# Raw rows copied SBUF to SBUF into the mixing layout, pair products turned on VectorE, dense layers by one tile

**Trace summary.** How to read it: one execution, slowest core, us unless ns; L and a number is a source line. 1 busy time by engine, 2 the same in 40 slices (tenths; PEclk the granted TensorE clock), 3 DMA queues, 4 the chain that set the end, 5 groups by cost and what they waited for, 6 DMA issues and landing times.

```text
span 632.3 us, 17060 instructions
## 1 busy us (share of the span) xinstructions
PE 522.8 (83%) x6867; PEld 414.2 (66%) x6867; DVE 370.8 (59%) x845; ACT 283.9 (45%) x774; POOL 400.9 (63%) x425
## 2 busy tenths in 40 slices
PE   3767653849589989979899959997999699999877
PEld 3764542638377877767587738785778577867665
DVE  5533391745738676738486826684577647774510
ACT  0511141434536555535466525554455446555422
POOL 6777777777777777777777777777777774000000
PEclk9857775878879999979899969998999899999999
DMA  6716173483756778666758673869386936463310
GB/s 187 224 27 133 28 145 33 91 141 44 160 59 134 106 133 110 140 79 132 102 114 119 137 97 46 181 82 160 45 174 63 186 46 145 58 155 61 41 35 2
DMA packets 146955, 65.66 MB, mean 104 GB/s; under 512 B 131309, under 2 KB 132333, under 8 KB 146877
## 3 DMA queue, kind: packets, MB, share of 16 engines
q1 hardware_dynamic: 133566, 50.92, 40.9%
q0 software_dynamic: 13312, 13.66, 16.6%
HBM read 41.99 MB, written 22.55 MB: 102 GB/s over the span
## 4 chain that ended last, share of the span: by engine, by line
POOL 59%; issue 20%; PE 11%; DMA 7%; ACT 2%; DVE 1%; SPq 0%; ACTq 0%; DVEq 0%
POOL e_sb L406 59%; PE pW L627 3%; DMA z_dram<-zs 3%; DMA zb<-z_dram 2%; DMA e_sb<-tbl,idx_all 1%; PE pY L581 1%; PE pM L562 1%; PE pA L664 1%; PE pZ L497 1%; PE pA L522 1%; PE pA L700 1%; DMA idx_all<-ids 1%; PE pA L535 1%; PE pA L601 0%; PE pY L575 0%
## 5 line engine op out<-in xcount | busy, mean ns | idle before, releaser
L406 POOL DMA_INDIRECT e_sb<-tbl,idx_all x416 | 399.9, 961 | 129.1 <-issue 126.4
L1229 DVE TENSOR_REDUCE ssq<-sq 128x16 f32<-128x512 f32 x128 | 81.9, 681 | 52.9 <-ACT sq L926 51.0
L926 ACT ACTIVATE sq<-pY 128x512 f32<-128x512 f32 x128 | 69.5, 595 | 53.0 <-PE pY L581 53.0
L1242 DVE TENSOR_TENSOR T<-pY,rstd 128x512 f32<-128x512 f32 x128 | 88.5, 692 | 4.4
L522 PE MATMUL pA<-ident,e_sb 128*128 128x128 f32 x208 | 38.4, 335 | 56.6 <-DMA e_sb<-tbl,idx_all 56.6
L562 PE MATMUL pM<-mixw,en_sb 104*128 104x128 f32 x512 | 75.0, 293 | 2.7 <-DMA en_sb<-e_dram 2.7
L562 PEld LDWEIGHTS pM<-mixw,en_sb 104*128 104x128 f32 x512 | 68.5, 204 | 12.4 <-issue 7.5
L522 PEld LDWEIGHTS pA<-ident,e_sb 128*128 128x128 f32 x208 | 30.7, 174 | 64.3 <-DMA e_sb<-tbl,idx_all 60.9
L497 PE MATMUL pZ<-T 128*32 128x34 f32 x4096 | 60.2, 201 | 14.2 <-DVE T L1242 14.0
L581 PE MATMUL pY<-m_sb,lhs 64*128 64x256 f32 x512 | 70.7, 391 | 0.0
L497 PEld LDWEIGHTS pZ<-T 128*32 128x32 f32 x4096 | 45.7, 112 | 37.6 <-DVE T L1242 20.3
(11 more groups left out here) (162 smaller groups left out, 673.4 us busy)
## 6 DMA issues: line engine op xcount, KB each, us to landing
e_dram<-es_sb SPq DMA_DIRECT2D x32, 416.0 KB
en_sb<-e_dram SPq DMA_DIRECT2D x32, 416.0 KB
z_dram<-zs SPq DMA_DIRECT2D x32, 272.0 KB
zb<-z_dram SPq DMA_DIRECT2D x16, 544.0 KB
e_sb<-tbl,idx_all POOLq DMA_INDIRECT x416, 2.5
dt_all<-dT SPq DMA_DIRECT2D x2, 1024.0 KB, 5.3
wl<-WlT SPq DMA_DIRECT2D x1, 1024.0 KB
w<-W SPq DMA_DIRECT2D x2, 512.0 KB
```

Of the source, the lines that this page charges most:

```text
L406: pool.indirect_dma_start(out=e_sb[v][:, n * D:(n + 1) * D], out_offset=None, in_=tables[n], in_offset=bass.IndirectOffsetOnAxis(ap=idx_al ...
L926: nc.scalar.activation(sq[:, h, :], pY[:, h, :], ACT.Square).then_inc(sq_ready, 1)
L1229: V.tensor_reduce(ssq[:, h, :], sq[:, h, :].rearrange("e (b p) -> e b p", p=P), X, ALU.add)\
L1242: V.tensor_tensor(T[:, GC * c + h:GC * (c + 1):2, :, 0:P], pY[:, h, :].rearrange("e (k j p) -> e k j p", j=J, p=P), rstd2[:, h, :].rearran ...
```

**Old kernel.**

| | before |
| --- | --- |
| time, median of 3 | 630.61 us (629.83 to 636.68) |
| profiled execution | 633.99 us, span 632.3 us |
| TensorE matmul busy | 522.8 us (83%) |
| VectorE busy | 370.8 us (59%) |
| ScalarE busy | 283.9 us (45%) |
| GpSimd busy | 400.9 us (63%) |
| DMA queue of SyncE | 133566 packets, 50.92 MB, 40.9% of 16 engines |
| DMA queue of the gathers | 13312 packets, 13.66 MB, 16.6% |
| mean granted TensorE clock | 0.908 of full speed |

**Task.**

```python
e = jnp.stack([tbl_0[ids[:, 0]], ..., tbl_25[ids[:, 25]]], axis=1)      # (2048, 26, 64)
x = layer_norm(dense_t @ Wd.T, gd, bd)
y = layer_norm(jnp.einsum('bnd,ed->bne', sparse_t, Ws), gs, bs)         # sparse_t is e
y = jnp.einsum('bne,pn->bep', y, Wsi)
y = layer_norm(y, gsi, bsi)
T = jnp.concatenate([x[:, None, :], jnp.swapaxes(y, 1, 2)], axis=1)     # (2048, 33, 128)
Z = jnp.einsum('bnd,bmd->bnm', T, T)
z = layer_norm(Z[:, TRIL_I, TRIL_J] @ Wl.T, gl, bl)[:, :384]            # the rest masked to 0
h = jnp.concatenate([z, r_dense_t], axis=1)
h = jnp.maximum(h @ W_top1 + b_top1, 0.0)
h = jnp.maximum(h @ W_top2 + b_top2, 0.0)
return h @ W_top3
```

**Modification.** The gathered rows are copied unscaled from e_sb to en_sb by DMAs inside SBUF, one for each table and tile, quarter by quarter as they land; a sample's place is now 32 j + g, and each group of tables takes 32 partitions, 26 of them filled. The factors of the first normalization are turned with a 32x32 VectorE transpose, and VectorE scales the rows in en_sb in four chunks. The pair products are turned into zb by another VectorE transpose, and neither path touches DRAM any more. The pair products have one PSUM bank, and a new bank (pX) serves the dense layers, which take one tile at a time. GpSimd waits for the products of the first normalization and for the copied rows of a buffer. Every engine has a new order of work.

```diff
-JN = J * NS
+N32 = 32
+JN = J * N32
+Q = ((0, 8), (8, 16), (16, 24), (24, NS))
...
-        rstd1 = sb("rstd1", [TB, NS])
-        es_sb = sb("es_sb", [TB, NS, D])
+        rstd1 = sb("rstd1", [TB, N32])
+        rstd1T = sb("rstd1T", [JN, G])
...
-        zs = [sb(f"zs{v}", [JP, G, W34]) for v in range(2)]
-        zb = [sb(f"zb{v}", [TB, P, W34]) for v in range(2)]
+        zs = sb("zs", [JP, G, W34])
+        zb = sb("zb", [TB, W34, P])
...
-        pZ = ps("pZ", [128, 2, 512])
+        pZ = ps("pZ", [128, 512])
+        pX = ps("pX", [128, 512])
...
         @block.sync
-            def z_store(tz, w, h):
-                sp.wait_ge(zs_ready, 4 * (2 * tz + h + 1))
-                sp.sem_inc(sp_step, 1)
-                half = slice(G // 2 * h, G // 2 * (h + 1))
-                sp.dma_start(z_dram[bass.ds(tz, 1)].rearrange("o g j p q -> (o j p) g q")[:, half, :],
-                             zs[w][:, half, :]).then_inc(zs_stored[w], 16)
-            def tile(i, u):
-                t = 2 * i + u
-                v = 1 - u
-                if exists(t - 1):
-                    z_store(t - 1, v, 1)
-                    sp.wait_ge(zs_stored[v], 32 * (i + u))
-                    sp.sem_inc(sp_step, 1)
-                    if later(t - 2):
-                        sp.wait_ge(cz_dve, 7 * (t - 2))
-                        sp.sem_inc(sp_step, 1)
-                        sp.wait_ge(cz_act, 2 * (t - 2))
-                    sp.sem_inc(sp_step, 1)
-                    sp.dma_start(zb[v][:, :, :],
-                                 z_dram[bass.ds(t - 1, 1)].rearrange("o g j p q -> (o g j) p q"))\
-                      .then_inc(zb_loaded[v], 16)
-                if exists(t + 1):
-                    for h in range(2):
-                        half = slice(NS // 2 * h, NS // 2 * (h + 1))
-                        sp.wait_ge(scaled, 2 * (t + 1) + h + 1)
-                        sp.sem_inc(sp_step, 1)
-                        sp.dma_start(e_dram[bass.ds(t + 1, 1)].rearrange("o (b n) d -> (o b) n d", n=NS)[:, half, :],
-                                     es_sb[:, half, :]).then_inc(es_stored[v], 16)
-                    sp.wait_ge(es_stored[v], 32 * (i + u + 1))
-                    sp.sem_inc(sp_step, 1)
-                    if later(4 * t):
-                        sp.wait_ge(mix_full, 4 * t)
-                    sp.sem_inc(sp_step, 1)
-                    for h in range(2):
-                        half = slice(G // 2 * h, G // 2 * (h + 1))
-                        sp.dma_start(en_sb[v][:, half, :],
-                                     e_dram[bass.ds(t + 1, 1)].rearrange("o (g k) d -> (o k) g d", k=JN)[:, half, :])\
-                            .then_inc(en_loaded[v][h], 16)
-                if exists(t):
-                    z_store(t, u, 0)
-            tiles(sp, tile)
-            sp.wait_ge(y_ready, NT // 2)
+            def copy_rows(s, q):
+                v = s % 2
+                a, b = Q[q]
+                if q == 0:
+                    if s < 2:
+                        sp.wait_ge(en_cleared, s + 1)
+                    else:
+                        sp.wait_ge(mix_full, 4 * (s - 1))
+                sp.wait_ge(gathered[v][q], 16 * (b - a) * (s // 2 + 1))
+                for n in range(a, b):
+                    sp.dma_start(en_sb[v][n:JN:N32, :, :], e_sb[v][:, n * D:(n + 1) * D]).then_inc(rows_copied[v], 16)
+            for s in range(NT):
+                for q in range(4):
+                    copy_rows(s, q)
+            sp.wait_ge(y_ready, NT)
...
         @block.gpsimd
...
             for t in range(NT):
-                i, v = t // 2, t % 2
+                v = t % 2
                 if t >= 2:
-                    pool.wait_ge(scaled, 2 * (t - 1))
+                    pool.wait_ge(ege_ready, 4 * (t - 1))
+                    pool.wait_ge(rows_copied[v], 16 * NS * (t // 2))
                 for n in range(NS):
                     pool.indirect_dma_start(
                         out=e_sb[v][:, n * D:(n + 1) * D], out_offset=None, in_=tables[n],
                         in_offset=bass.IndirectOffsetOnAxis(ap=idx_all[:, t, n:n + 1], axis=0))\
-                        .then_inc(first_rows[v][n // 8] if i == 0 else gathered[v], 16)
+                        .then_inc(gathered[v][n // 8], 16)
...
         @block.tensor
...
+            def mix(t, c):
+                if not exists(t):
+                    return
+                n = 4 * t + c
+                pe.wait_ge(scaled, n + 1)
+                if n >= 1:
+                    pe.wait_ge(m_ready, n)
+                else:
+                    pe.wait_ge(late_dve, 3)
+                for k in range(4):
+                    g = GC * c + 2 * k
+                    last = mm(pM[:, 128 * k:128 * (k + 1)], en_sb[t % 2][:, g:g + 2, :], mixw[:, :, :],
+                              start=True, stop=True)
+                last.then_inc(mix_full, 1)
+            def z_half(t, c, h):
+                if not exists(t):
+                    return
+                n = 4 * t + c
+                pe.wait_ge(t_ready, 2 * n + h + 1)
+                if h == 0:
+                    pe.wait_ge(xcol_ready, n + 1)
+                    if n >= 1:
+                        pe.wait_ge(zs_ready, n)
                     else:
+                        pe.wait_ge(late_dve, 3)
+                for k in range(4):
+                    a = 2 * k + h
+                    for j in range(J):
+                        last = mm(pZ[P * j:P * (j + 1), W34 * a:W34 * (a + 1)], T[:, GC * c + a, j, 0:P],
+                                  T[:, GC * c + a, j, :], start=True, stop=True)
+                last.then_inc(z_full, 1)
+            def mlp_dense(t, half):
+                if not exists(t):
+                    return
+                if half == 0 and t >= 1:
+                    pe.wait_ge(y_ready, t)
+                for m in (2 * half, 2 * half + 1):
+                    for k in (3, 4):
+                        mm(pX[:, TB * m:TB * (m + 1)], w1[:, k, 128 * m:128 * (m + 1)],
+                           dt_all[:, k - 3, TB * t:TB * (t + 1)], start=(m == 0 and k == 3), stop=False)
+            def mlp_first(t, half):
+                if not exists(t):
+                    return
+                pe.wait_ge(hT_ready, 3 * (t + 1))
+                for m in (2 * half, 2 * half + 1):
                     for k in range(3):
+                        last = mm(pX[:, TB * m:TB * (m + 1)], w1[:, k, 128 * m:128 * (m + 1)], hT[:, k, :],
+                                  start=False, stop=(m == 3 and k == 2))
+                if half == 1:
                     last.then_inc(h1_full, 1)
+            def mlp_second(t, m):
+                if not exists(t):
+                    return
+                pe.wait_ge(h1_ready, 4 * (t + 1))
+                for k in range(4):
+                    last = mm(pX[:, TB * m:TB * (m + 1)], w2[:, k, 128 * m:128 * (m + 1)], h1T[:, k, 0:TB],
+                              start=(k == 0), stop=(k == 3))
+                if m == 1:
+                    last.then_inc(h2_full, 1)
...
+            for t in range(-1, NT + 2):
+                mlp_dense(t - 2, 1)
+                z_half(t - 1, 1, 0)
+                z_half(t - 1, 1, 1)
+                ln1_transpose(t, 2)
+                project(t - 1, 3)
+                z_half(t - 1, 2, 0)
+                ln1_gram(t, 2)
+                ln1_transpose(t, 3)
+                z_half(t - 1, 2, 1)
+                ln1_gram(t, 3)
+                mlp_first(t - 2, 0)
+                mlp_first(t - 2, 1)
+                z_half(t - 1, 3, 0)
+                z_half(t - 1, 3, 1)
+                mlp_second(t - 2, 0)
+                mix(t, 0)
+                mlp_second(t - 2, 1)
+                project(t, 0)
+                mix(t, 1)
+                mlp_third(t - 2)
+                mix(t, 2)
+                pairs(t - 1)
+                mlp_dense(t - 1, 0)
+                z_half(t, 0, 0)
+                project(t, 1)
+                ln1_transpose(t + 1, 0)
+                wl_product(t - 1, WL_EARLY)
+                wl_product(t - 1, WL_LATE)
+                ln1_transpose(t + 1, 1)
+                project(t, 2)
+                if t == -1:
+                    late()
+                ln1_gram(t + 1, 0)
+                z_half(t, 0, 1)
+                ln1_gram(t + 1, 1)
+                mix(t, 3)
+                z_transpose(t - 1)
...
         @block.vector
...
+            def ln1_product(s, q):
+                if not exists(s):
+                    return
+                v, (a, b) = s % 2, Q[q]
+                dve.wait_ge(gathered[v][q], 16 * (b - a) * (s // 2 + 1))
+                dve.wait_ge(gram_full, 4 * s + q + 1)
+                V.tensor_tensor(ege[:, a:b, :], pA[:, q % 2, 0:D * (b - a)].rearrange("b (n d) -> b n d", d=D),
+                                e_sb[v][:, D * a:D * b].rearrange("b (n d) -> b n d", d=D), ALU.mult)\
+                    .then_inc(ege_ready, 1)
+            def ln1_turn(s):
```

(303 more changed lines are left out.)

744 lines of the change are left out of this document (155 added, 589 removed).

**After the run.** New time over old: 0.9337, so faster.

| | before | after |
| --- | --- | --- |
| time, median of 4 | 631.34 us (629.83 to 636.68) | 590.29 us (588.77 to 592.09) |
| ratio, with 95% interval | | 0.9337 (0.9275 to 0.9398) |
| span of the profiled execution | 632.3 us | 586.8 us |
| TensorE matmul busy | 522.8 us (83%) | 516.2 us (88%) |
| VectorE busy | 370.8 us (59%) | 422.9 us (72%) |

A forecast was written before the change was run, and what follows sets the result against it. The prediction took the gathers to pace the kernel, ending at about 531 us again; earlier mixing saves 22 us and the turn 7 us: 632 - 22 - 7 = 603 us. It predicted 604 us, range 592 to 628 us.

The forecast's parts named there:

- The gathers still end near 531 us: GpSimd's 416 gather issues all stay, with waits on releases about a tile old; last gather again at about 531 us.
- Tile 15 lands near 536 us, and its mixing starts 8 to 10 us later, near 545 us: Last tile: mixing at about 545 us instead of 567.78 us, 22 us less.
- Only the last quarter's product, its root and the scaling lie between landing and mixing: Last tile's first normalization: raw rows are copied while the gather runs, leaving an estimated 8 to 10 us before mixing.
- From the mixing to the last pair products as long as before: Last tile: the 41.1 us from mixing to pair transposes was shortened only by 7 us, for the pair products' DRAM trip.
- The turn saves 7 us against the last trip through DRAM: Last tile's pair products: a VectorE turn of 2 to 4 us replaces 10.4 us through DRAM; 7 us taken off.
- The end behind the pair transposes as before, 23.4 us: After the last tile's pair transposes: the kernel before takes 23.4 us to the end, and nothing was taken off.
- The dense layers by one tile cost about 1 us a tile more, hidden under the gathers: TensorE dense layers: 56 matmuls a tile at 133 ns against 28 at 233 ns, 1 us more a tile, hidden.
- The strongest way to slower, TensorE needing more than 32.5 us a tile: TensorE, with one pair-product bank: at 35 us a tile, end about 643 us; slower by over 1% given 0.14.

**Why the prediction missed its range.**

The main cause of the gain: the gathers set the pace before and after, with the last one issued at 530.0 and 528.4 us, and the kernel after mixes the last tile (tile 15) 9.1 us after that issue where the kernel before took 37.8 us. These 28.7 us are 63% of the 45.5 us by which the profiled spans differ; with a second profiled execution of the kernel after, 12.8 us and a span of 592.9 us, it is 25.0 of 39.4 us, 63% again. The end follows the mixing: in six profiled executions of five kernels with the new order the first mixing of tile 15 moved from 9.1 to 24.4 us behind the last gather, and the rest from there to the end stayed within 48.8 to 49.5 us. Before, that rest was 64.5 us; these 15.2 us are the other third of the gain.

The prediction named the mechanism and the direction rightly, and forecast 604 us with a range from 592 us; 590.29 us was measured, just below it. Two terms of its sum were too large. From the mixing of the last tile to the end it left 57.5 us (41.1 less 7 to the pair transposes, and 23.4 behind them); two profiled executions of the kernel after took 49.3 and 49.2 us. And it put the mixing at 545 us; it came at 537.55 us in the one and at 543.68 us in the other. Point by point:

- *The gathers still end near 531 us.* Right: the last issue began at 528.4 us, and at 530.9 us in the second profiled execution, against 530.0 us before.
- *Tile 15 lands near 536 us, and its mixing starts 8 to 10 us later, near 545 us.* Too late by 7.4 us in the first execution and by 1.3 us in the second. No row stood for the landing. In the first execution the last transposes of the tile began at 531.51 us, so its rows had landed by then, and from there to the mixing it was 6 us.
- *Only the last quarter's product, its root and the scaling lie between landing and mixing.* The row copies lay there too: in the first execution the scaling waited 0.65 us for the last of them, which SyncE issued until 534.31 us. In the second, TensorE itself came later, with the last transposes at 537.64 us.
- *What makes the distance short.* A single wait for the whole tile, put back with nothing else changed, raised the distance to 24.4 us and the time from 0.934 to 0.9519 of before. The trip of the rows through DRAM, put back alone, raised the distance to 17.4 us; its time, 0.9394 of before, is not clear of the kernel after. Taken from the distances 9.1 and 12.8 us of the two profiled executions, that is 12 to 15 us for the wait and 5 to 8 us for the trip, each from one profiled execution. The rest of the 28.7 us, 6 to 12 us, was not tried by itself, and its cause stays open: before, the trip stood behind the scaling, and the order spread the steps of the first normalization over the iteration ahead of the mixing.
- *From the mixing to the last pair products as long as before.* This was implied and wrong: 23.0 us in place of 27.8. No experiment tried it alone; the timelines show what went away. Before, two blocks of the two-tile dense layer, 5.2 us of matmuls, stand between the second and the third projection of the last tile (576.03 and 583.82 us); after, the four projections follow at 539.75, 545.76, 550.80 and 555.84 us.
- *The turn saves 7 us against the last trip through DRAM.* Right in size: from the last pair products to their transposes 13.4 us became 5.6 us, 7.8 us less, and the turn, put at 2 to 4 us without a row, took 2.22 us. But the saving was not had outside the new order. In the kernel before, the turn alone made the time 1.0103 of what it was: only 2.7 us were won behind the mixing, since TensorE reached the pair transposes at 611.31 us, behind dense layers that ended there, and the gathers ended 4.4 us later.
- *The end behind the pair transposes as before, 23.4 us.* Wrong: it took 20.6 us, another 2.8 us.
- *The dense layers by one tile cost about 1 us a tile more, hidden under the gathers.* Hidden, yes: between 400 and 500 us TensorE was busy for 91.27 us after and 93.28 us before, and GpSimd for 75.93 and 75.62 us. The 1 us itself was not measured.
- *The strongest way to slower, TensorE needing more than 32.5 us a tile.* It did not happen: the gathers ended no later. The margin is thin, though. With extra stores ahead of the last row copies the mixing of tile 15 followed that of tile 14 by 29.8 us while TensorE hardly waited, so by these numbers TensorE can make up an estimated 3 us of a delay in each tile of 32.5 us.

The rival explanation, that less DMA traffic is the gain, does not hold as far as it was tried: with extra stores behind the row copies the queue of SyncE was again busy for 39.2% (40.9% before the change), and the time was 591.84 us against 591.12 us. These stores bring back the packets but only 28.37 MB of the 50.92 MB, and no loads from DRAM. Nor does the higher mean clock of TensorE explain it: the granted clock was lower before in stretches such as 100 to 200 us (0.82 against 1.00), in which the gathers set the pace in both kernels, and behind the last gather, from 530 us on, it was 1.00 before and 0.97 after.

**What to carry to other kernels.**

When one engine issues transfers at a fixed pace from start to end, other work that keeps up and does not stretch the issues costs nothing until the last of them; what counts is the distance from that issue to the end. Shorten it by starting on parts of a tile as they land: here one wait for the whole tile was worth 12 to 15 us. Look also at steps that the order spreads over a whole iteration ahead of their use; that the hop through DRAM forced this order here is an argument and was not tried. A part of such a change tried alone in the old order can lose, as the turn did, when it also stretches the engine that sets the pace.

**What the runs showed of the hardware.**

- VectorE can stretch gathers issued by GpSimd, and the operation made a difference. With the turn alone in the kernel before, while VectorE multiplied two SBUF operands of 128x832 (0.99 to 1.03 us), gathers took 1.48 and 1.57 us in place of 0.94 us; during a 2.25 us VectorE transpose the gather took 0.94 us. Not every gather beside such a product was longer: in the kernel before, two of them ran from 356.86 us for 1.99 us, and the gathers issued at 356.55 and 357.80 us took 0.95 and 0.94 us. The Trainium skill (SBUF — State Buffer, Who interferes with whom) says that a VectorE instruction with two SBUF inputs contends with a GpSimd instruction that reads SBUF, and one with at most one SBUF input outside the two-port modes does not; the long gathers agree, if the issue of a gather counts as such a GpSimd instruction, which no run here shows by itself. The same section tells of a probe in which this operation did not stall DMA; here gathers beside it were longer, and the measurement decides.
- Stores on one queue went with late rows on another. With 4096 small stores a tile issued ahead of the last row copies, SyncE waited until 537.29 us for gathered rows of the third quarter, which in the kernel without the stores it began to copy at 528.33 us; the distance was 21.4 us. With the same stores behind the copies it was 10.2 us. The times do not tell the two apart (0.9376 and 0.9355 of before), and the distances are of one profiled execution each.
- TensorE's clock fell behind a pause right at the end. In the kernel after TensorE was nearly idle from 571.6 to 573.9 us, and the granted clock of the 24 dense matmuls that followed at 575.65 us was 0.64, a stretch partly at 1.2 and partly at 2.4 GHz; they took 4.48 us, where the same 24 took 2.94 us at 557.72 us. A pause alone does not do it: in the kernel before TensorE idled 2.35 us ahead of 608.92 us, and the clock from 568 to 632 us was 1.00. Windows of the kernel after (busy PE, PEld, DVE, ACT, POOL, then clock):

```profile
571.60:573.90 2.30, 0.05 (x2) 0.04 (x1) 1.72 (x4) 0.29 (x1) 0.00 (x0) 1.00 0.00 0
573.90:575.60 1.70, 1.40 (x11) 1.21 (x11) 0.00 (x0) 1.16 (x3) 0.00 (x0) 0.97 0.00 0
575.60:580.20 4.60, 4.48 (x24) 4.29 (x24) 0.00 (x0) 0.03 (x2) 0.00 (x0) 0.64 0.00 0
```
